# Causal attention with score matmuls over 75 rows, three small chunks first, and operands kept and loaded by halves of the sequence

## The chip, the cores and the metric

The kernel runs on the eight cores of one Trainium2 chip. Each core computes the whole of this stage for one sequence of 1024 positions (four sequences, two cores for each). On a core five engines work side by side and wait for each other through semaphores: TensorE (PE, with its weight loads as PEld), VectorE (DVE), ScalarE (ACT), GpSimd (POOL) and SyncE (SP), which here issues every DMA. The metric is the device time in microseconds of the slowest core.

## The reference

A chain of eight layers on `x` of shape (4, 1024, 128). The fifth is causal attention with 16 heads of 8 dimensions on the layer-normed input, all of it in float32:

```python
Q, K, V = (heads(WQ), heads(WK), heads(WV))          # (B, 16, 1024, 8)
score = jnp.einsum('bhqd,bhkd->bhqk', Q, K) / jnp.sqrt(8)
score = score + mask                                  # -inf above the diagonal
score = score - jnp.max(score, axis=-1, keepdims=True)
score = jnp.exp(score)
score = score / jnp.sum(score, axis=-1, keepdims=True)
out = jnp.einsum('bhqk,bhkd->bhqd', score, V)
return out.transpose(0, 2, 1, 3).reshape(B, S, E) @ WO
```

The other seven layers (a state-space scan, two routed feed-forward layers, band attention, a larger scan, two local transformers) are the same in both kernels.

## The kernel before

**Tiling.** The 16 heads are four groups of four; the 1024 query positions are two halves of 512. A *chunk* is one group and one half, (group, half). A chunk of half 0 has 4 query tiles and 4 key tiles of 128, one of half 1 has 4 query tiles and 8 key tiles. `CausalOrder.CHUNKS` (L1218) sets their order.

**Operands.** Q and K in float32 are each split into three bfloat16 parts (`parts`: ACT L1652 and L1648, DVE L1694, POOL L1485). A product of 3 by 3 parts over 8 dimensions takes 72 contraction rows, which `QK` holds per group, q and k. Rows 96 to 98 hold the negated row maximum (three parts, on the q side) against ones (on the k side); the rest of rows 72 to 127 is zero, written by four DMAs from `c_pads` (L1362). Group 0 gets its rows on PE by 16 *picks* (L1531: selection matmuls over the three parts, copied to `QK` by ACT and DVE). Groups 1 to 3 go through DRAM: SP writes the parts of a group (`keep`, L1458 and L1459) and reads them back spread over the 72 rows (`load_round`, q at L1400 and k at L1403).

**Two passes per chunk.** First pass: a *score step* is up to four matmuls into one PSUM bank (L1556, with the mask added on the diagonal tile at L1559), and one DVE maximum over it (L1731). There are 152 such steps, 11 in a chunk of half 0 and 27 in one of half 1; three banks take turns, so PE can be three steps ahead of DVE. After a chunk's last score step DVE joins the maxima (L1736); two score steps later comes the *turn*: PE transposes the maxima (L1564), DVE negates and splits them into three parts (L1738 to L1720), and SP sends the three parts to rows 96 to 98 (`maxima`, L1453). Second pass: the scores again, transposed, with the maximum already subtracted (L1594, three other banks), the exponential on ACT (L1676), the diagonal cut by POOL (L1499), and per key tile the *values* product (L1610, float32, four heads in four column strips of bank 6 or 7 by half). At a chunk's end ACT copies that bank out (L1667), PE transposes it and DVE divides by the row sum (*normal*, L1578 and L1743 to L1746).

**What sets the order.** `CausalOrder.lay` places the steps of PE one after the other by its own guesses of the time of a step on each engine; ACT, POOL and DVE follow in the same order. Nothing is reordered at run time: a PE instruction that waits holds up all that stands behind it. The first step of a second pass waits until the maxima of its chunk have landed, the first score step of a group until its rows are loaded, and the first of all for the picks and for `cleared`, which counts the four pad DMAs and the mask:

```python
pe.wait_ge(cleared.sem, cleared.at(16 * CLEARED))
...
if kt == 0 and heads[0] == 0:
    pe.wait_ge(peaks_in.sem, peaks_in.at(16 * PARTS * (c + 1)))
```

SP's queue is written out by hand (L1441 to L1471), and SP also runs in order.

Of the kernel before, what the change touches and what calls it, by code (L numbers as in the profile page):

```python
# [1211 lines left out]
class CausalOrder:  # L1212
# [5 lines left out]
    CHUNKS = [(0, 0), (0, 1), (1, 0), (1, 1), (2, 0), (2, 1), (3, 1), (3, 0)]  # L1218
# [36 lines left out]
    def lay(self, stream):  # L1255
# [5 lines left out]
        while s < len(stream) or j < len(self.seconds) or t < len(self.tiles) or normals_due:  # L1261
# [29 lines left out]
            elif what == "second":  # L1291
# [6 lines left out]
                act = max(act, pe + 0.25, value_end[tile - 4] + 0.2 if tile >= 4 else 0.0) + 0.2 + cols * 0.00084  # L1298
                act_end.append(act)
                j += 1  # L1300
            else:
# [3 lines left out]
                else:  # L1305
# [3 lines left out]
                    cost = 0.15 + cols * 0.00104 if step[0] == "score" else 1.5  # L1309
# [4 lines left out]
                ring_end.append(dve)  # L1314
# [6 lines left out]
def causal_attention(k):  # L1321
# [15 lines left out]
    PEAK = 96  # L1337
# [11 lines left out]
    VS = k.zpart(0).rearrange("p j (h e) -> p j h e", h=IN)  # L1349
# [15 lines left out]
    kept_q = nc.dram_tensor("causal_parts_q", (GROUPS, HALVES, PARTS, IN * HD, BANK), BF16).ap()  # L1365
    kept_k = nc.dram_tensor("causal_parts_k", (GROUPS, PARTS, IN * HD, SEQ), BF16).ap()

    def q_columns(h, t, count=IN * BANK):
# [9 lines left out]
    written = [k.count(f"causal_written{g}") for g in range(GROUPS)]  # L1378
    loaded = [k.count(f"causal_loaded{s}") for s in range(SLOTS)]
    peaks_in = k.count("causal_peaks_in")  # L1380
    with ExitStack() as mem:
# [10 lines left out]
        low = sb("low", [IN * PER_HALF, 2, P])  # L1392
# [12 lines left out]
        CH = [(c, m) for c in range(TOK // BANK) for m in range(2)]  # L1405
        PICKS = [(c, m, h) for c in range(HALVES) for m in range(2) for h in range(IN)]
# [1939 lines left out]
```

## Time and profile before

| | |
|---|---|
| median of 3 runs | 940.28 us (939.91 to 963.3) |
| the profiled execution's own time | 938.91 us |
| its span (slowest core, core 4) | 937.2 us |
| span of the other cores | 925.0 to 935.2 us |
| busy over the span | PE 710.6, DVE 602.3, ACT 429.1, POOL 417.2 us |
| causal attention, from its layernorm to its last addition | 217.5 to 395.1 us of the span |
| first score step on PE, last turn on DVE | 243.5, 362.0 us |

Times in the rows are microseconds from the start of the span of core 4. Matmul ends are modelled, so a busy PE isn't a PE at its peak. A number in brackets at the end of a timeline row is the idle time before it and what ended it.

### The profile page before, as it was taken

How to read it: one execution, taken by the hardware profiler on the slowest of the kernel's cores; microseconds unless marked ns; L12 is line 12 of the kernel's file. 1: busy time of each engine (PE TensorE's matmuls, PEld its weight loads, DVE VectorE, ACT ScalarE, POOL GpSimd, SP SyncE). 2: the span in 40 equal slices, each digit the busy share in tenths (PEclk: the TensorE clock that was granted, in tenths of full speed). 3: DMA queues.
4: the chain of work that ended last, by engine and by line, in shares of the span. 5: the costliest groups of instructions: out<-in, count | busy, mean ns of one | idle time of the engine just before them, and what ended most of it. 6: DMA issues, size and time to landing. Idle time of an engine off the chain costs nothing. (4 is left out here: it accounts for less than half of the span.)

```text
span 937.2 us, 14556 instructions; the slowest of 8 cores (925.0 to 937.2 us)
## 1 busy us (share of the span) xinstructions
PE 710.6 (76%) x5084; PEld 406.8 (43%) x5084; DVE 602.3 (64%) x1227; ACT 429.1 (46%) x854; POOL 417.2 (45%) x358
## 2 busy tenths in 40 slices
PE   3388687777679999869887898766566666888776
PEld 1011355454333343336665577542223333575465
DVE  4499534634499894277746585448899957747523
ACT  4544123323236667447643575436433414644542
POOL 3297202203011231379803785121699729814821
PEclk9689989987899999999989899989598898999888
DMA  5872000005611000011100011001466311100110
GB/s 151 259 199 67 11 1 23 12 1 125 153 53 53 2 2 2 25 41 37 36 13 13 12 36 37 1 17 48 159 202 211 102 54 23 36 13 12 24 24 12
DMA packets 19246, 53.85 MB, mean 57 GB/s; under 512 B 4223, under 2 KB 7231, under 8 KB 18223
## 3 DMA queue, kind: packets, MB, share of 16 engines
q1 hardware_dynamic: 19175, 52.94, 19.9%
q8 instruction: 41, 0.67, 0.3%
q14 instruction: 30, 0.25, 0.1%
HBM read 44.00 MB, written 1.64 MB: 49 GB/s over the span
## 5 line engine op out<-in xcount | busy, mean ns | idle before, releaser
L1731 DVE TENSOR_REDUCE causal_peak_parts<-psum 128x1 f32<-128x512 f32 (+3 forms) x152 | 91.0, 653 | 18.8 <-PE psum L1559 15.0
L1676 ACT ACTIVATE arena<-psum 128x512 f32<-128x512 f32 (+1 forms) x152 | 76.3, 583 | 40.2 <-PE psum L1594 40.0
L2497 POOL TENSOR_TENSOR arena<-arena,w_minus_half 128x16 f32<-128x16 f32 x27 | 78.6, 2910 | 34.2 <-DVE arena L2350 34.2
L1499 POOL TENSOR_SCALAR_AFFINE_SELECT arena<-arena 128x128 f32<-128x128 f32 (+2 forms) x88 | 30.2, 345 | 121.0 <-ACT arena L1676 117.5
L987 POOL TENSOR_TENSOR arena<-arena 128x1024 f32<-128x1024 f32 (+1 forms) x32 | 73.9, 2335 | 20.4 <-POOLq L680 13.8
L2240 ACT ACTIVATE arena<-psum,arena 128x128 f32<-128x128 f32 x208 | 56.6, 383 | 56.4 <-DVE arena L2366 56.4
L1986 PE MATMUL psum<-weights_layers,arena 128*128 128x512 f32 x108 | 59.1, 674 | 17.4 <-DVE arena L2339 10.1
L1556 PE MATMUL psum<-arena 128*128 128x512 bf16 (+3 forms) x192 | 57.9, 347 | 10.6 <-DMA causal_mask<-in_c_causal 6.2
L982 ACT ACTIVATE psum<-arena,weights_later 128x1024 f32<-128x1024 f32 x32 | 35.7, 1118 | 54.2 <-DVE arena L1016 52.3
L2492 POOL TENSOR_TENSOR arena<-arena 128x1024 f32<-128x1024 f32 x23 | 54.1, 2354 | 7.6 <-DVE arena L2339 7.6
L3255 PE MATMUL psum<-w_identb 128*128 128x512 bf16 x162 | 44.6, 429 | 12.5 <-PEq L581 3.8
L2506 POOL TENSOR_TENSOR arena<-arena 128x1024 f32<-128x1024 f32 x27 | 51.3, 1901 | 3.8 <-POOL arena L2500 3.5
L2358 DVE COPY arena<-psum 128x512 f32<-128x512 f32 x26 | 18.0, 691 | 53.9 <-PE psum L2003 53.7
L1594 PE MATMUL psum<-arena 128*128 128x512 bf16 (+3 forms) x192 | 50.0, 333 | 2.6 <-ACT arena L1676 2.4
L1016 DVE TENSOR_TENSOR_SCAN arena<-psum,arena 128x644 f32<-128x644 f32 x32 | 49.7, 1553 | 0.0
L216 POOL TENSOR_TENSOR ln_rstd<-ln_var,w_minus_half 128x4 f32<-128x4 f32 x16 | 16.3, 1016 | 72.6 <-DVE ln_var L141 72.6
L953 PE MATMUL psum<-arena,m_sel 96*128 96x132 bf16 x64 | 17.4, 362 | 40.7 <-DVE arena L1024 29.8
L971 PE MATMUL psum<-arena,weights_first 128*128 128x512 f32 (+1 forms) x128 | 47.4, 499 | 0.8 <-DVE arena L1024 0.8
L2735 POOL TENSOR_SCALAR arena<-arena 128x2 f32<-128x2 f32 (+2 forms) x11 | 2.1, 192 | 103.1 <-DVE arena L2695 103.1
L2215 ACT ACTIVATE arena<-psum 128x1024 f32<-128x1024 f32 x27 | 28.3, 1049 | 38.6 <-PE psum L1986 38.6
L317 POOL TENSOR_TENSOR arena<-arena 128x1024 f32<-128x1024 f32 (+1 forms) x17 | 37.6, 2220 | 14.8 <-DMA arena<-scan_rows_small 14.8
L347 DVE TENSOR_TENSOR_SCAN arena<-psum,arena 128x1024 f32<-128x1024 f32 x16 | 36.5, 2284 | 7.7 <-POOL arena L317 7.6
(367 smaller groups left out, 1744.0 us busy)
## 6 DMA issues: line engine op xcount, KB each, us to landing
arena<-scan_rows_large SPq DMA_DIRECT2D x32, 512.0 KB, 4.4
arena<-scan_rows_small SPq DMA_DIRECT2D x32, 256.0 KB, 4.3
arena<-arena SPq DMA_DIRECT2D x54, 130.0 KB, 2.4
arena<-in_c_pads SPq DMA_DIRECT2D x4, 896.0 KB
weights_layers<-in_pack_layers SPq DMA_DIRECT2D x1, 3378.0 KB, 20.8
weights_later<-in_pack_later SPq DMA_DIRECT2D x1, 2094.5 KB, 12.3
arena<-causal_parts_q SPq DMA_DIRECT2D x9, 192.0 KB
arena<-causal_parts_k SPq DMA_DIRECT2D x9, 192.0 KB
```

Source lines behind the costliest of these rows:

```text
L971: mm = pe.matmul(bank[6 + c][:, span], k.ident, weight[:, i % 2, c * BANK:(c + 1) * BANK][:, span], start=False, stop=i % J == J - 1, skip ...
L987: pool.tensor_tensor(inputs[i % 4][:, span], lane(k, i % LANES)[:, span], DU[:, i // J, span], ALU.mult).then_inc(input_up.sem, 1)
L1016: dve.tensor_tensor_scan(state[:, i % 2, PRE:], decay(i)[:, PRE:], inputs[i % 4][:, PRE:], carry[:, i % 2:i % 2 + 1], ALU.mult, ALU.add).t ...
L1556: mm = pe.matmul(o, QK[:, r, 0, q_columns(hh, qt * P, P)], QK[:, r, 1, col + part_of * BANK:col + part_of * BANK + size], start=True, stop ...
L1594: mm = pe.matmul(o, QK[:, r, 1, col + kt * P:col + (kt + 1) * P], QK[:, r, 0, q_columns(hh, lo, size)], start=True, stop=True)
L1676: act.activation(probs_of(t)[:, heads[0]:heads[0] + len(heads), lo - half * BANK:hi - half * BANK], place, ACT.Exp, scale=SCALE).then_inc( ...
L1731: dve.tensor_reduce(part[:, heads[0]:heads[0] + len(heads), qt, part_of:part_of + 1].rearrange("p h a -> p (h a)"), place[:, 0:len(heads) ...
L1986: mm = pe.matmul(bank[pair_of(i) + m], columns(i), w["wqkv"][:, m * INNER:(m + 1) * INNER], start=True, stop=True)
L2240: e = act.activation(PR[:, s, h, :], two(3)[:, h * P:(h + 1) * P], ACT.Exp, bias=LOW[:, s, h:h + 1])
L2492: pool.tensor_tensor(COS[s4], COS[s4], SIN[s4], ALU.add).then_inc(ready2.sem, 1)
L2497: pool.tensor_tensor(RN[:, s4, :], SS[:, s4, :], k.minus_half[:, 0:2 * HEADS], ALU.pow).then_inc(rn_in.sem, 1)
L2506: pool.tensor_tensor(heads, heads, RN[:, s4, :].unsqueeze(2).broadcast_to([P, 2 * HEADS, HD]), ALU.mult).then_inc(rot.sem, 1)
```

## The change

- `PEAK` is row 72 instead of 96, `USED` is 75: the score matmuls of both passes take rows 0 to 74 of `QK` instead of all 128. The pads are 3 rows instead of 56.
- The chunks go (0,0), (1,0), (2,0), (0,1), (1,1), (2,1), (3,1), (3,0) instead of (0,0), (0,1), (1,0), (1,1), (2,0), (2,1), (3,1), (3,0).
- Only half 0 of group 0 is picked (8 picks, all ahead of the first score step); half 1 of group 0 goes through DRAM like the others. `keep` and `load_round` become `keep(g, half)` and `load_half(r, half)`: one store of q and k together, and per half one load for q and three for k. There are 7 half-loads instead of 3 rounds.
- `lay` counts a maximum at 0.08 instead of 0.15 us beside its columns, with 0.08 added for its result, and an exponential at 0.05 instead of 0.2, with 0.12 added.
- A turn on DVE is four operations instead of five, and SP sends each part as soon as it is there.
- The values are copied for each chunk into one of two buffers instead of for each group into one.
- ACT waits for the stores to DRAM at the third key tile instead of ahead of all exponentials.

```diff
-    CHUNKS = [(0, 0), (0, 1), (1, 0), (1, 1), (2, 0), (2, 1), (3, 1), (3, 0)]
+    CHUNKS = [(0, 0), (1, 0), (2, 0), (0, 1), (1, 1), (2, 1), (3, 1), (3, 0)]
...
-                act = max(act, pe + 0.25, value_end[tile - 4] + 0.2 if tile >= 4 else 0.0) + 0.2 + cols * 0.00084
-                act_end.append(act)
+                act = max(act, pe + 0.25, value_end[tile - 4] + 0.2 if tile >= 4 else 0.0) + 0.05 + cols * 0.00084
+                act_end.append(act + 0.12)
...
-                    cost = 0.15 + cols * 0.00104 if step[0] == "score" else 1.5
+                    cost = 0.08 + cols * 0.00104 if step[0] == "score" else 1.5
...
-                ring_end.append(dve)
+                ring_end.append(dve + 0.08)
...
-    PEAK = 96
+    PEAK = ROWS
+    USED = ROWS + PARTS
...
-            sp.dma_start(QK[ROWS:P, s, :, :], k.dram["c_pads"]).then_inc(cleared.sem, 16)
+            sp.dma_start(QK[ROWS:USED, s, :, :], k.dram["c_pads"]).then_inc(cleared.sem, 16)
...
-        def load_round(sp, r):
-
-            sp.wait_ge(written[r].sem, written[r].at(48))
+        def load_half(sp, r, half):
+
+            sp.wait_ge(written[r][half].sem, written[r][half].at(16))
+            cols = columns(0, half * BANK)
+            of_q = kept[r, half, 0].rearrange("c (e h) t -> (c e) (h t)", e=HD)
+            sp.dma_start(QK[0:ROWS, r, 0, cols], of_q.unsqueeze(0).broadcast_to([PARTS, PARTS * HD, IN * BANK])).then_inc(loaded[r][half].sem, 16)
             for a in range(PARTS):
-                rows = slice(a * PARTS * HD, (a + 1) * PARTS * HD)
-                sp.dma_start(QK[rows, r, 0, :].rearrange("p (n x) -> p n x", n=HALVES),
-                             kept_q[r].rearrange("n c (e h) t -> (c e) n (h t)", e=HD)).then_inc(loaded[r].sem, 16)
-                of_part = kept_k[r, a].rearrange("(e h) t -> e (h t)", e=HD)
-                sp.dma_start(QK[rows, r, 1, :], of_part.unsqueeze(0).broadcast_to([PARTS, HD, GROUP])).then_inc(loaded[r].sem, 16)
+                of_part = kept[r, half, 1, a].rearrange("(e h) t -> e (h t)", e=HD)
+                sp.dma_start(QK[a * PARTS * HD:(a + 1) * PARTS * HD, r, 1, cols],
+                             of_part.unsqueeze(0).broadcast_to([PARTS, HD, IN * BANK])).then_inc(loaded[r][half].sem, 16)
...
-                keep(1)
-                keep(2)
-                load_round(sp, 1)
-                keep(3)
+                for half in range(HALVES):
+                    for count in (first, second, third):
+                        sp.wait_ge(count.sem, count.at(2 * half + 2))
+                    if half == 0:
+                        for g in range(1, GROUPS):
+                            keep(g, 0)
+                        load_half(sp, 1, 0)
+                load_half(sp, 2, 0)
+                for g in range(GROUPS):
+                    keep(g, 1)
                 maxima(0)
-                load_round(sp, 2)
+                load_half(sp, 0, 1)
                 maxima(1)
-                load_round(sp, 3)
-                for g in range(2, len(CHUNKS)):
+                load_half(sp, 3, 0)
+                load_half(sp, 1, 1)
+                maxima(2)
+                load_half(sp, 2, 1)
+                load_half(sp, 3, 1)
+                for g in range(3, len(CHUNKS)):
                     maxima(g)
...
-                            mm = pe.matmul(o, QK[:, r, 0, q_columns(hh, qt * P, P)], QK[:, r, 1, col + part_of * BANK:col + part_of * BANK + size],
+                            mm = pe.matmul(o, QK[0:USED, r, 0, columns(hh, qt * P, P)], QK[0:USED, r, 1, columns(hh, part_of * BANK, size)],
...
-                for n in range(len(PICKS) // 2):
+                for n in range(len(PICKS)):
                     pick(n)
...
-                        if picks and at > 2:
-                            pick(picks.pop(0))
...
-                    dve.tensor_copy(lowb[:, 0, :], low[:, 0, :]).then_inc(split.sem, 1)
...
+                    dve.tensor_scalar(lowb[:, 0, :], maxima, -1.0, None, ALU.mult).then_inc(split.sem, 1)
```

On SP, the queue from the mask to the second set of maxima. Before (L1458, L1459 store the parts, L1400 and L1403 load q and k, L1453 sends maxima):

```order
L1443 DMA causal_mask<-in_c_causal 128x128
L1458 DMA causal_parts_q<-arena 32x3x512 x2
L1459 DMA causal_parts_k<-arena 32x3x1024
L1458 DMA causal_parts_q<-arena 32x3x512 x2
L1459 DMA causal_parts_k<-arena 32x3x1024
L1400 DMA arena<-causal_parts_q 24x2x2048
L1403 DMA arena<-causal_parts_k 24x1x4096
```

and now from the first half-load to the fourth set of maxima (L1454 stores, L1401 and L1404 load q and k, L1450 sends maxima):

```order
L1401 DMA arena<-causal_parts_kept 72x1x2048
L1404 DMA arena<-causal_parts_kept 24x1x2048 x3
L1454 DMA causal_parts_kept<-arena 32x6x512 x4
L1450 DMA arena<-causal_low_parts 1x16x128 x3
L1401 DMA arena<-causal_parts_kept 72x1x2048
L1404 DMA arena<-causal_parts_kept 24x1x2048 x3
L1450 DMA arena<-causal_low_parts 1x16x128 x3
L1401 DMA arena<-causal_parts_kept 72x1x2048
L1404 DMA arena<-causal_parts_kept 24x1x2048 x3
L1401 DMA arena<-causal_parts_kept 72x1x2048
L1404 DMA arena<-causal_parts_kept 24x1x2048 x3
L1450 DMA arena<-causal_low_parts 1x16x128 x3
```

One q load covers all 72 rows where three covered 24 each; the maxima of chunks 0, 1 and 2 stand behind two, three and five half-loads, where those of chunk 0 and 1 stood behind one and two rounds and those of chunk 2 behind the third.

On PE, the first step of the second pass of chunk 2 (in each piece the row that reads 128x512 alone, right ahead of the turn L1564 before, and right behind the 256-column score steps L1569 and L1572 now). Before:

```order
L1594 MATMUL psum<-arena 128x256 x2
L1556 MATMUL psum<-arena 128x256
L1559 MATMUL psum<-causal_mask,w_identb 128x128
L1556 MATMUL psum<-arena 128x256
L1559 MATMUL psum<-causal_mask,w_identb 128x128
L1594 MATMUL psum<-arena 128x128 x4
L1594 MATMUL psum<-arena 128x512
L1564 MATMUL psum<-weights_first,causal_top 16x128
```

Now:

```order
L1606 MATMUL psum<-arena 128x128 x4
L1569 MATMUL psum<-arena 128x256
L1572 MATMUL psum<-causal_mask,w_identb 128x128
L1569 MATMUL psum<-arena 128x256
L1572 MATMUL psum<-causal_mask,w_identb 128x128
L1606 MATMUL psum<-arena 128x512
```

Between the turn of chunk 2 and this row there stood 27 score steps; now there are 8.

On PE, what stands behind the last turn (chunk 7). Before:

```order
L1564 MATMUL psum<-weights_first,causal_top 16x128
L1594 MATMUL psum<-arena 128x384 x2
L1610 MATMUL psum<-arena,Z 32x512 x4
L1594 MATMUL psum<-arena 128x256 x4
L1594 MATMUL psum<-arena 128x128 x4
L1610 MATMUL psum<-arena,Z 32x384 x4
```

Now (L1577 is the turn, L1606 the second pass, L1622 the values):

```order
L1577 MATMUL psum<-weights_first,causal_top 16x128
L1606 MATMUL psum<-arena 128x512 x2
L1622 MATMUL psum<-arena 32x512 x4
L1606 MATMUL psum<-arena 128x512 x3
L1622 MATMUL psum<-arena 32x512 x4
L1606 MATMUL psum<-arena 128x384 x4
L1622 MATMUL psum<-arena 32x512 x4
L1606 MATMUL psum<-arena 128x256 x4
L1606 MATMUL psum<-arena 128x128 x4
L1622 MATMUL psum<-arena 32x384 x4
```

Behind the last score step there are now 50 exponentials and 18 values tiles, where there were 43 and 16.

## Rows read from the trace of the kernel before

**Rows 1.** Stretches: span, busy us (instructions) by engine, granted clock, DMA share, GB/s.

```profile
core 4: us, PE busy (x) PEld busy (x) DVE busy (x) ACT busy (x) POOL busy (x), PEclk, DMA share, GB/s
243.50:249.50 6.00, 5.98 (x28) 3.72 (x29) 2.70 (x5) 1.16 (x2) 0.00 (x0) 0.52 0.53 126
249.50:262.00 12.50, 10.20 (x52) 4.39 (x51) 10.51 (x22) 3.49 (x6) 0.00 (x0) 0.90 0.27 81
262.00:300.00 38.00, 34.47 (x225) 13.11 (x224) 34.27 (x67) 19.33 (x37) 6.12 (x19) 0.94 0.19 63
300.00:340.00 40.00, 39.62 (x312) 16.92 (x310) 36.56 (x76) 25.42 (x51) 11.25 (x32) 1.00 0.01 3
340.00:361.00 21.00, 20.89 (x159) 8.38 (x156) 18.21 (x37) 12.62 (x25) 2.91 (x8) 1.00 0.01 1
361.00:389.70 28.70, 27.03 (x210) 9.56 (x209) 4.38 (x13) 23.41 (x49) 11.12 (x32) 1.00 0.01 2
281.40:293.60 12.20, 12.16 (x74) 4.46 (x73) 11.15 (x23) 8.48 (x16) 0.00 (x0) 0.92 0.31 100
```

**Rows 2.** Waits, 243 to 395 us: waiter, for whom, total us, times, longest.

```profile
ACT arena L1676 <- PE psum L1594: 40.0, 34, 8.2
PE psum L1556 <- DMA causal_mask<-in_c_causal: 6.2, 1, 6.2
```

**Rows 3.** Timeline: start, duration, engine, line, operation, [idle before, released by].

```profile
230.53 2.27 POOL L1485 TENSOR_TENSOR arena<-arena 128x512 bf16<-128x512 f32 x2 [0.59 <-ACT arena L1648]
...
237.32 0.69 DVE L1703 CAST arena<-psum 72x512 bf16<-72x512 f32 x1 [0.61 <-PE psum L1531]
...
243.52 0.27 PE L1556 MATMUL psum<-arena 128*128 128x128 bf16 x1 [6.24 <-DMA causal_mask<-in_c_causal]
...
244.64 1.91 DVE L1731 TENSOR_REDUCE causal_peak_parts<-psum 128x4 f32<-128x512 f32 x3 [6.63 <-PE psum L1559]
...
256.93 0.27 DVE L1738 TENSOR_SCALAR causal_low<-psum 16x128 f32<-16x128 f32 x1
...
362.03 0.28 DVE L1738 TENSOR_SCALAR causal_low<-psum 16x128 f32<-16x128 f32 x1 [0.66 <-PE psum L1564]
```

**Rows 4.** Groups by line and shape, 217 to 400 us: count, busy, mean ns, idle before.

```profile
L1731 DVE TENSOR_REDUCE causal_peak_parts<-psum 128x1 f32<-128x512 f32 x96 | 61.0, 681 | 6.8 <-PE psum L1559 3.3 <-PE psum L1556 2.6
...
L1731 DVE TENSOR_REDUCE causal_peak_parts<-psum 128x1 f32<-128x384 f32 x32 | 16.2, 546 | 4.8 <-PE psum L1559 4.8
...
L1712 DVE CAST causal_low_parts<-causal_low 16x128 bf16<-16x128 f32 x8 | 1.8, 220 | 0.8
```

**Rows 5.** DMA stretches: the last column is GB/s, the one before it the share.

```profile
245.20:246.50 1.30, 1.30 (x7) 0.75 (x6) 1.30 (x3) 0.00 (x0) 0.00 (x0) 0.50 0.69 145
...
254.70:257.00 2.30, 1.37 (x5) 0.32 (x5) 2.14 (x5) 0.34 (x1) 0.00 (x0) 1.00 0.19 78
```

**Rows 6.** DMA issues, and maxima from issue to landing.

```profile
arena<-in_c_pads SPq DMA_DIRECT2D x4, 896.0 KB
...
260.87 0.77 SPq L1403 DMA_DIRECT2D arena<-causal_parts_k  x1
...
286.67 1.81 SPq L1453 DMA_DIRECT2D arena<-causal_low_parts  x3
...
DMA to landing us min/median/max: 1.6/1.7/6.8
```

**Rows 7.** Weight loads of 96 rows (another stage) and of 128 rows.

```profile
L953 PEld LDWEIGHTS psum<-arena,m_sel x64: 95/99/151, 661.7 to 752.5; 96*128 96x128 bf16 x64
...
L1594 PEld LDWEIGHTS psum<-arena 128*128 128x128 bf16 x192 | 16.3, 99 | 27.0 <-ACT arena L1676 18.4 <-issue 2.6 <-DMA arena<-causal_low_parts 0.3
```

**Rows 8.** Timeline of one key tile behind the last score step: values, exponentials, values.

```profile
371.51 1.07 PE L1610 MATMUL psum<-arena,Z 128*32 128x512 f32 x8
...
372.94 2.06 ACT L1676 ACTIVATE arena<-psum 128x512 f32<-128x512 f32 x4 [0.33 <-PE psum L1594]
...
373.91 1.06 PE L1610 MATMUL psum<-arena,Z 128*32 128x512 f32 x8
```

More of the change, by code:

```diff
@@ L1377, in causal_attention @@
      peak, split, inverse, ready) = [k.count("causal_" + n) for n in names]
-    written = [k.count(f"causal_written{g}") for g in range(GROUPS)]
-    loaded = [k.count(f"causal_loaded{s}") for s in range(SLOTS)]
+    written = [[k.count(f"causal_written{g}_{half}") for half in range(HALVES)] for g in range(GROUPS)]
+    loaded = [[k.count(f"causal_loaded{g}_{half}") for half in range(HALVES)] for g in range(GROUPS)]
+    LOADS = 16 * (1 + PARTS)
     peaks_in = k.count("causal_peaks_in")
@@ L1443, in _ @@
                 sp.dma_start(mask[:, :], k.dram["c_causal"]).then_inc(cleared.sem, 16)
-                for count in (first, second, third):
-                    sp.wait_ge(count.sem, count.at(len(CH)))
                 def maxima(g):
                     r, half = CHUNKS[g]
-                    sp.wait_ge(split.sem, split.at(4 * g + 4))
                     for a in range(PARTS):
-                        into = QK[PEAK + a:PEAK + a + 1, r, 0, q_columns(0, half * BANK)].rearrange("a (p c) -> a p c", p=IN * PER_HALF)
+                        sp.wait_ge(split.sem, split.at(PARTS * g + a + 1))
@@ L1453, in maxima, with keep @@
+                        into = QK[PEAK + a:PEAK + a + 1, r, 0, columns(0, half * BANK)].rearrange("a (p c) -> a p c", p=IN * PER_HALF)
                         sp.dma_start(into, lowb[:, a, :]).then_inc(peaks_in.sem, 16)
-                def keep(g):
+                def keep(g, half):
                     rows = slice(g * IN * HD, (g + 1) * IN * HD)
-                    for half in range(HALVES):
-                        sp.dma_start(kept_q[g, half].rearrange("a q t -> q a t"), parts[rows, 0, :, half * BANK:(half + 1) * BANK]).then_inc(written[g].sem, 16)
-                    sp.dma_start(kept_k[g].rearrange("a q t -> q a t"), parts[rows, 1]).then_inc(written[g].sem, 16)
@@ L1499, in cap_probs @@
                     pool.affine_select(place, place, [[0, len(heads)], [1, P]], ALU.is_ge, 0.0, base=0, channel_multiplier=-1).then_inc(capped.sem, 1)
+                pool.wait_ge(ready.sem, ready.at(4))
+                for vs in VS:
+                    pool.memset(vs[:, :, :, HD:HD + 1], 1.0).then_inc(ready.sem, 1)
                 values(0)
-                ends = {max(t for t, (c, _) in enumerate(TILES_OF) if CHUNKS[c][0] == r): r for r in range(GROUPS - 1)}
+                values(1)
+                ends = {t: c for c, t in enumerate(order.last_tile[0:-2])}
                 for kind, at in order.pe:
@@ L1506, in _ @@
                     elif kind == "values" and at in ends:
-                        values(ends[at] + 1)
+                        values(ends[at] + 2)
             @block.tensor
@@ L1530, in pick @@
                     for a in range(PARTS):
-                        mm = pe.matmul(bank[4 + n % 4][0:ROWS, :], PICK[:, m, a, h, :], parts[:, m, a, c * BANK:(c + 1) * BANK],
+                        mm = pe.matmul(bank[4 + n % 4][0:ROWS, :], PICK[:, m, a, h, :], parts[:, m, a, 0:BANK],
                                        start=a == 0, stop=a == PARTS - 1)
                     mm.then_inc(pick_up.sem, 1)
-                ring = [0]
+                ring, arrived = [0], [(0, 0)]
                 def enter(n):
@@ L1609, in values @@
                     for hh in range(IN):
-                        mm = pe.matmul(bank[6 + half][STRIP * hh:STRIP * (hh + 1), at:], VS[:, kt, hh, :],
+                        mm = pe.matmul(bank[6 + half][STRIP * hh:STRIP * (hh + 1), at:], VS[c % 2][:, kt, hh, :],
                                        probs_of(t)[:, hh, at:], start=kt == 0, stop=kt == 4 * half + 3)
@@ L1628, in _ @@
                     elif kind == "ring":
-                        if picks and at > 2:
-                            pick(picks.pop(0))
-                        if full[at] == ("score", order.last_score[0] + 1):
-                            while picks:
-                                pick(picks.pop(0))
-                            wait_picked(pe, len(PICKS))
                         ring_step(at)
@@ L1679, in _ @@
                 act.wait_ge(third.sem, third.at(len(CH)))
-                for count in written[1:]:
-                    act.wait_ge(count.sem, count.at(48))
                 for kind, at in order.act:
```

86 lines of the change are left out of this document (43 added, 43 removed).

## The prediction

> **What bounds the kernel now.** I read the stretches first, then the waits, then the timeline at the places the stretches point to. Before 262 us the stage starts up: PE stands idle for 6.24 us in front of its first score step because the mask and the pads, which share one counter, have not landed [rows 2, 3], and runs the next 6 us at a granted clock of 0.52, the 1.2 GHz level [rows 1]. Between the first turn (256.93) and the last (362.03, [rows 3]), 105.1 us, VectorE's maxima set the pace: from 262 to 361 DVE is busy 34.27 + 36.56 + 18.21 = 89.0 of 99 us, while ACT waits for PE (40.0 us in all, [rows 2]) and PE's busy time only shows that it streams into a full ring of banks. Behind the last turn DVE has 4.38 us of work and ACT 23.41 of 28.7 [rows 1]: there PE and ACT finish the remaining second passes together. So a change pays in three places: how early the first turn comes, how long it is from first to last turn, and how much is left behind the last.
>
> **The sum, against the profiled execution's own time of 938.91 us** (span 937.2; the median of the runs is 940.28, 1.4 above it).
>
> *Start.* The pads shrink from 896 KB in each of four DMAs [rows 6] to 3/56 of that, 192 KB together, 2.5 us even at the 78 GB/s of [rows 5], and are issued long before the last pick copy ends at 237.32 + 0.69 = 238.0 [rows 3]. That copy becomes the last thing that the first score step waits for. From first score step to first reduce it took 244.64 − 243.52 = 1.1 us at the low clock; I take 0.9, so the first reduce comes at 238.9 instead of 244.64, **−5.7**. Then 13 reduces to the first turn, nine of 512 columns at 0.635 and four of 384 at 0.506 [rows 4], 7.7 us, and 0.4 for joining: 247.0. Before, eight picks and their copies stood between those reduces and it took until 256.93. First turn: **−9.9**.
>
> *First to last turn.* Four small terms. (a) One DVE operation of 0.22 us [rows 4] less in each of seven turns: −1.5. (b) DVE's idle time, 10.0 us of 99 [rows 1], should shrink, because the planner's new guesses put 7 exponentials and 2 values tiles behind the last score step that stood ahead of it. Bounds 0 and −6; I take −2.0, near 0, because PE already is the busier engine there by its rows. (c) The first second pass starts right behind the half-load of (2,0), whose maxima stand behind it: +1.0, between 0 and one whole half-load less what PE still has in its ring. (d) The maxima of chunk 2, the one large term.
>
> (d) in steps. A half-load moves 576 KiB into 72 rows of q and 72 of k. The k loads of before, which have the form of all four new loads (a threefold repeat ahead of 24 rows), ran at 78 GB/s and a share of 0.19, three of sixteen engines [rows 5]. At that rate a half-load takes 7.6 us, and they queue behind one another on the same three. The chain starts when POOL has split half 0 (its first operation of that row ends at 230.53 + 1.14 = 231.7, [rows 3]), an issue of 0.77, a landing of 1.7 and another issue of 0.77 later [rows 6]: about 235.2. Five half-loads stand ahead of the maxima of chunk 2: 5 × 7.6 = 38.0; four stores of 192 KiB, spread over sixteen engines at 26 GB/s each, 1.9; gaps 1.0. The maxima start at 276.1 and land 1.7 later, at 277.8. PE comes to the second pass of chunk 2 much earlier: the turn of chunk 2 follows the first by 22 reduces at (61.0 + 16.2)/128 = 0.60 [rows 4], two turns of about 1.4, and 2 to 3 us idle: 266. Eight reduces more, 5.1, and a normal: DVE has nothing left at 271.7. It restarts half a us after the landing, at 278.3: 6.6 us idle. Behind the waiting PE instruction stand the score steps (DVE starves) and all values products (ACT follows). PE idles 6 to 8 us, as long as it did ahead of 243.52; after that it got 0.52 for 6 us [rows 1], and there one score step of 512 columns needs more than a reduce, so I add 1.4. Together **+8.0**. For orientation: before, the slowest set of maxima landed after 6.8 us, against 1.7 in the median [rows 6], for the same reason (round 3's k loads stood ahead of it), but there 27 score steps lay between turn and second pass and covered it; now 8 do.
>
> From first to last turn: 105.1 − 1.5 − 2.0 + 1.0 + 8.0 = 110.6, last turn at 357.6 instead of 362.03.
>
> *Tail.* Behind the last score step 7 exponentials and 2 values tiles more. PE's work alone, 2 tiles of 1.07 and seven steps of about 0.2, is 3.4; a key tile takes 373.91 − 371.51 = 2.40 with its four exponentials [rows 8], two of them 4.8. I take **+4.5**.
>
> *Net.* −9.9 + 5.5 + 4.5 = +0.1: **939.0** of own time, 940.4 as a median.
>
> *Priced at nothing.* 75 rows instead of 128: a weight load of 96 rows takes 99 ns like one of 128 [rows 7], and the columns that stream are the same. The eight ACT and DVE copies of the dropped picks are counted in the first turn. ACT's wait for the stores comes at its third key tile, some 15 us after they are issued; without that cover ACT has 40 us of waiting to spend [rows 2]. Values copies on POOL are double-buffered and POOL is busy 6.12 of 38 us [rows 1]. Three chunks in a row now share one bank for values, so PE waits for ACT's copy of it: 0 to 4 us, hidden while DVE paces. Sending each part of the maxima as soon as it is ready saves at most two operations of 0.22 for each chunk, on a landing that is late only in (d).
>
> **The price of the half-load** decides the sign. The sum has no stall at 6.3 us or less, and each 0.1 us above that costs 0.5. From below: before's q loads ran at a share of 0.69 (eleven engines) and 145 GB/s [rows 5]; with q spread like that only 288 KiB and a share of the rest stay on the three, 4.8 us. From above: round 3 took 12.2 us at 100 GB/s [rows 1], in which each of the three engines carried 192 KiB of k and 48 of q, 19.7 KiB a us: at that pace 9.8 us. I take 7.6 because the new q load has the k loads' form. The Trainium skill ("DMA: Bandwidth & Descriptors", Rules for kernel authors) states that an outermost dimension smaller than 16, a leading zero-stride broadcast for instance, confines the whole DMA to that many engines. The share of 0.19 in [rows 5] agrees; by that rule this change puts q on three engines too, the 7.6 of the sum, where a q load spread over eleven would give 932.4.
>
> **Rivals.**
> *B, no stall.* The half-loads take 6.3 us or less, or the score phase before it runs slower than I count, so that PE arrives late. For it: 0.69 in [rows 5] for a q load of the same bytes. Against it: the form of the new load. Own time 939.0 − 8 = 931.0, median 932.4; if DVE's idle time falls by all 6 us as well, 928.4. Chance 0.25.
> *C, slower.* Loads queue longer. Place: PE's first second-pass step of chunk 2, waiting for the maxima on SP's queue. From 7.6 to 9.8 the wait grows by 5 × 2.2 = 11 us: 951.4; it is slower than before from 7.6 us on. For it: the 19.7 KiB a us of round 3, and the maxima landing of 6.8 us. Against: there two kinds of load ran together. 945 to 951, chance 0.17.
> *D, the rows count.* If matmul time went by rows, 75 of 128, PE would fall behind DVE and ACT everywhere; DVE would still pace, and only the tail could shrink, toward ACT's 23.41 of 28.7: −5, median 935. Equal weight loads [rows 7] speak against it. Chance 0.03.
> *A, as summed:* 936 to 945, chance 0.55.
>
> **From these to the numbers.** The forecast is A's, 940.5. The range 930 to 949 leaves out the lower end of B (about 0.06) and the upper of C (about 0.06), and some of what I have not thought of. A measurement of this kernel can tell about 2% (18.8 us) from no change; 921.5 lies below even B with every gain, 959 above C's end: faster 0.02, same 0.95, slower 0.03.
>
> **What would show it.** The wait for the mask gone and the first reduce near 239; first turn near 247. DMA share near 0.19 without a break from 235 to 290. One wait of PE for the maxima, 6 to 8 us, between 268 and 279, with a low granted clock behind it, and the slowest maxima landing in about 10 us instead of 6.8. Last turn near 357.6, 4 us earlier than before, and the stage ending where it did. I am wrong if that wait is missing (B), if DMA stretches show eight or more engines busy in the loads, or if the tail behind the last turn isn't 4 us longer.

## The result: slower by 1.4%, where no change was forecast

The median is 952.78 us (950.06 to 956.07) against 940.1 us for the kernel before, ratio 1.0142, interval 1.0100 to 1.0184. Forecast were 940.5 us and a range of 930 to 949. The profiled execution took 950.06 us; its spans are 942.4 to 948.4 us, 945.6 us on core 4, which is read here because the rows of before are core 4's. Over the slowest span PE is busy 729.0 us, DVE 600.4, ACT 425.3 and POOL 420.0. In many executions of any of these kernels some cores run the whole stage at a lower granted clock (0.81 on cores 4 and 5 of warm75), so below a stage is read on the other cores alone, the *full-clock cores*, and a ratio over whole executions says less than the stage does.

The timeline of core 4 after the change, at the places of [rows 3] (L1709 the last copy of a pick, L1569 the first score step, L1735 the first reduce, L1718 the first operation of the first and of the last turn):

```profile
238.98 0.69 DVE L1709 CAST arena<-psum 72x512 bf16<-72x512 f32 x1 [0.61 <-PE psum L1542]
...
239.92 0.22 PE L1569 MATMUL psum<-arena 75*128 75x128 bf16 x1 [0.98 <-DVE arena L1709]
...
240.65 0.69 DVE L1735 TENSOR_REDUCE causal_peak_parts<-psum 128x4 f32<-128x512 f32 x1 [0.98 <-PE psum L1572]
...
248.77 0.27 DVE L1718 TENSOR_SCALAR causal_low_parts<-psum 16x128 bf16<-16x128 f32 x1
...
370.02 0.28 DVE L1718 TENSOR_SCALAR causal_low_parts<-psum 16x128 bf16<-16x128 f32 x1 [0.49 <-PE psum L1577]
```

The wait of 6.24 us for mask and pads is gone, as forecast, and the first turn comes at 248.8 instead of 256.9. But from first to last turn it now takes 121.3 us instead of 105.1, where 110.6 were forecast. The last values (the products that end the stage on PE) end at 401.2, against 389.7.

Where those 121.3 us go stands in the stretches of core 4 after the change (columns as in [rows 1]):

```profile
core 4: us, PE busy (x) PEld busy (x) DVE busy (x) ACT busy (x) POOL busy (x), PEclk, DMA share, GB/s
239.90:244.20 4.30, 3.55 (x27) 1.73 (x28) 3.55 (x7) 0.00 (x0) 0.00 (x0) 0.99 0.41 127
244.20:253.80 9.60, 8.62 (x40) 3.58 (x38) 8.94 (x20) 0.00 (x0) 0.00 (x0) 0.50 0.37 123
253.80:256.60 2.80, 0.01 (x1) 0.00 (x0) 1.14 (x3) 0.00 (x0) 0.00 (x0) 0.50 0.17 58
256.60:268.00 11.40, 11.35 (x52) 4.53 (x52) 4.72 (x10) 6.33 (x11) 3.18 (x10) 0.50 0.20 69
268.00:279.20 11.20, 11.04 (x92) 4.90 (x88) 9.75 (x21) 6.12 (x13) 3.81 (x12) 1.00 0.20 80
279.20:282.50 3.30, 0.02 (x1) 0.02 (x2) 1.22 (x3) 0.25 (x1) 0.87 (x2) 0.87 0.19 78
282.50:295.20 12.70, 12.70 (x56) 4.90 (x56) 6.05 (x11) 5.36 (x10) 3.14 (x10) 0.50 0.19 78
295.20:305.50 10.30, 8.15 (x63) 3.25 (x61) 9.91 (x22) 1.68 (x3) 1.45 (x3) 0.99 0.03 10
305.50:315.70 10.20, 10.07 (x35) 3.67 (x35) 6.63 (x11) 4.56 (x8) 0.00 (x0) 0.50 0.00 0
315.70:370.00 54.30, 53.58 (x370) 20.09 (x367) 49.47 (x97) 31.47 (x62) 8.36 (x24) 1.00 0.01 2
370.00:401.20 31.20, 29.68 (x229) 10.17 (x229) 3.53 (x10) 25.96 (x54) 11.59 (x34) 1.00 0.01 1
```

Read PEclk against the two busy columns. Three stretches, called *dips* below, run at 0.50, the 1.2 GHz level: 244.2 to 268.0, 282.5 to 295.2 and 305.5 to 315.7. In their full parts PE is busy throughout (11.35 of 11.40, 12.70 of 12.70, 10.07 of 10.20) and DVE is not (4.72, 6.05 and 6.63): there PE at half clock, not DVE, sets the pace. The second dip follows a wait of PE, the first began ahead of one and goes on behind it, the third follows none. The kernel before has the same kind of dip between its turns (core 4, columns as above), but it is short:

```profile
259.70:263.00 3.30, 3.30 (x11) 1.15 (x11) 3.30 (x6) 0.27 (x1) 0.00 (x0) 0.52 0.30 68
...
276.00:280.00 4.00, 2.31 (x15) 0.92 (x16) 3.76 (x12) 0.00 (x0) 0.00 (x0) 0.99 0.01 1
280.00:283.60 3.60, 3.60 (x13) 1.50 (x14) 3.45 (x7) 1.03 (x2) 0.00 (x0) 0.54 0.36 104
```

PE streams there as it does after the change, and 3.3 and 3.6 us later the clock is back. That difference, 3.5 against 10 to 24 us, had no place in the prediction.

Of the forecast wait, two lines of the timeline of core 4 after the change, one of its waits and the landing of its maxima (7.8 us against the 6.8 of [rows 6]):

```profile
256.65 1.04 PE L1606 MATMUL psum<-arena 75*128 75x512 bf16 x2 [2.84 <-DMA arena<-causal_low_parts]
...
282.48 0.61 PE L1606 MATMUL psum<-arena 75*128 75x512 bf16 x1 [3.29 <-DMA arena<-causal_low_parts]
...
PE psum L1606 <- DMA arena<-causal_low_parts: 6.1, 2, 3.3
...
DMA to landing us min/median/max: 1.6/2.2/7.8
```

PE waits twice, for the maxima of chunk 0 and of chunk 2.

### The profile page after: what moved, and what is told of

The parts are those of the page before. It is cut to its first block and busy times, and to the rows that moved or that the text cites. A ratio compares the mean times of both kernels' runs of the same rounds, so it can differ in the third digit from the quotient of the medians.

```text
span 948.4 us, 14516 instructions; the slowest of 8 cores (942.4 to 948.4 us)
## 1 busy us (share of the span) xinstructions
PE 729.0 (77%) x5060; PEld 410.7 (43%) x5060; DVE 600.4 (63%) x1219; ACT 425.3 (45%) x846; POOL 420.0 (44%) x364
## 5 line engine op out<-in xcount | busy, mean ns | idle before, releaser
L1735 DVE TENSOR_REDUCE causal_peak_parts<-psum 128x1 f32<-128x512 f32 (+3 forms) x152 | 91.1, 654 | 25.8 <-PE psum L1572 21.5
L1506 POOL TENSOR_SCALAR_AFFINE_SELECT arena<-arena 128x128 f32<-128x128 f32 (+2 forms) x88 | 30.2, 345 | 124.1 <-ACT arena L1684 121.3
L1569 PE MATMUL psum<-arena 75*128 75x512 bf16 (+3 forms) x192 | 63.2, 377 | 4.6 <-DVE causal_peak_parts L1735 3.1
L1606 PE MATMUL psum<-arena 75*128 75x512 bf16 (+3 forms) x192 | 54.3, 360 | 9.7 <-DMA arena<-causal_low_parts 7.9
L3258 PE MATMUL psum<-w_identb 128*128 128x512 bf16 x162 | 46.7, 445 | 12.3 <-PEq L2828 3.8
L953 PE MATMUL psum<-arena,m_sel 96*128 96x132 bf16 x64 | 17.1, 357 | 41.0 <-DVE arena L1024 30.1
L2050 PE MATMUL psum<-weights_first,arena 128*128 128x128 f32 x208 | 28.4, 280 | 15.6 <-ACT arena L2243 15.6
```

What stands on the lines that cost most here:

```text
L1569: mm = pe.matmul(o, QK[0:USED, r, 0, columns(hh, qt * P, P)], QK[0:USED, r, 1, columns(hh, part_of * BANK, size)], start=True, stop=True)
L1606: mm = pe.matmul(o, QK[0:USED, r, 1, columns(hh, kt * P, P)], QK[0:USED, r, 0, columns(hh, lo, size)], start=True, stop=True)
L1735: dve.tensor_reduce(part[:, heads[0]:heads[0] + len(heads), qt, part_of:part_of + 1].rearrange("p h a -> p (h a)"), place[:, 0:len(heads) ...
```

## The experiments

Theory R: matmuls over 75 rows leave the clock low where those over 128 raise it. Theory W: rows don't matter, the waits and the stretches of score steps alone lower it. Later theory L was added: half-loads on three engines are what PE waits for. In the table, us on full-clock cores: first score step to first turn, first to last turn, last turn to last values (the range over these cores, or one value where they agree within 0.5). The last column is the ratio to the kernel before over whole executions, where there is one.

| kernel | to first turn | first to last turn | behind | ratio to before |
|---|---|---|---|---|
| before | 12.1 to 13.4 | 104.5 to 105.2 | 27.7 | 1 |
| the change | 8.4 to 9.1 | 121.2 to 124.1 | 31.2 | 1.0142 |
| before75 | 10.7 | 113.3 | 27.7 | 1.0005 (0.9954 to 1.0056) |
| before99 | 10.7 | 108.6 | 27.7 | 0.9971 (0.9926 to 1.0016) |
| before_split | 10.7 | 113.0 to 113.7 | 27.7 | 1.0049 (1.0000 to 1.0097) |
| rows128 | 12.3 to 13.0 | 113.6 to 114.5 | 31.2 | 1.0245 (1.0170 to 1.0321) |
| maxima_first | 9.2 to 10.2 | 120.6 to 123.1 | 31.2 | 1.0228 (1.0114 to 1.0341) |
| both | 13.4 to 14.1 | 114.7 to 116.9 | 31.2 | 1.0208 (1.0041 to 1.0375) |
| spread | 8.4 | 107.9 to 110.3 | 31.2 | 1.0042 (0.9995 to 1.0089) |
| spread128 | 14.0 to 14.6 | 101.6 to 102.2 | 31.2 | 1.0052 (0.9998 to 1.0106) |
| warm75 | 8.6 | 100.7 to 111.1 | 31.2 | 0.9845 (0.9761 to 0.9929) |
| warm128 | 8.6 | 100.7 to 102.3 | 31.2 | 0.9849 (0.9800 to 0.9898) |
| oldcost | 8.4 | 108.8 to 110.6 | 28.4 | none |
| warm128old | 8.6 | 102.3 to 103.1 | 28.4 | none |
| warm_slow | 8.7 to 10.8 | 115.9 to 118.6 | 31.2 | 1.0109 (1.0029 to 1.0189) |
| best_again | 8.6 | 102.4 to 103.1 | 28.4 | 0.9898 (0.9834 to 0.9962) |

### Rows: rows128, before75, before99

```diff
 # rows128, on the change
-    USED = ROWS + PARTS
+    USED = P          # pads 56 rows again; groups 1 to 3 counted apart
```

> The changed kernel with score matmuls over 128 rows again (rows 75 to 127 zero; the pads of group 0 are waited for ahead of the first score step, the others ahead of the first step of group 1). Theory R (rows): matmuls over 75 rows leave TensorE at the 1.2 GHz level through stretches in which matmuls over 128 rows raise the clock, as in the trace of before, where dips end after 3 to 4 us; after the change they last 20, 13 and 10 us. Then the dips here shrink to 4 to 6 us, first to last turn falls from 121.2 us to about 109, and the time from 952.8 to about 942. Theory W (waits): the clock follows PE's waits and the stretches of score steps alone, whatever the rows: dips of 20, 13 and 10 us stay, first to last turn 120 to 122, time 952 to 955 (larger pads).

Measured: 113.9 instead of 121.5 us from first to last turn, between R's 109 and W's 120 to 122. The stretches of core 2, from PE's wait for chunk 2 on, and its waits:

```profile
281.00:285.40 4.40, 0.03 (x1) 0.00 (x0) 1.27 (x3) 0.30 (x1) 0.93 (x2) 0.99 0.19 78
285.40:292.00 6.60, 5.60 (x28) 1.91 (x29) 2.77 (x4) 2.13 (x4) 0.99 (x3) 0.50 0.19 79
292.00:340.00 48.00, 45.25 (x306) 16.88 (x304) 44.70 (x87) 23.42 (x47) 7.84 (x22) 1.00 0.04 14
...
PE psum L1608 <- DMA arena<-causal_low_parts: 8.4, 2, 5.4
PE psum L1571 <- DMA arena<-causal_parts_kept: 5.0, 1, 5.0
PE psum L1571 <- DMA causal_mask<-in_c_causal: 3.9, 1, 3.9
```

PE's two waits for maxima are there, 8.4 us and longer than the change's 6.1, but the clock is back 6.6 us after the second, not 12.7, and the third dip is gone. What the rows gave was paid again at the start: PE's first score step waits 3.9 us for the mask, which stands behind 3.6 MB of pads, and then 5.0 us for the half-load of (1,0), so the first turn comes 4 us later after the first score step. The time itself didn't fall (spans of 938.1 to 948.4 us on full-clock cores, 942.4 to 948.4 after the change); R is borne out in the stage, not yet in the sum.

```diff
 # before75, on the kernel before
-    PEAK = 96
+    PEAK = 72          # contraction over rows 0 to 74, pads of 3 rows
```

> The kernel before with that one part of the change: maxima in rows 72 to 74, score matmuls over 75 rows, pads of 3 rows. Both: the wait of 6.2 us for mask and pads goes, the first score step comes 4 to 6 us earlier. W: nothing else moves, time 934 to 937. R: dips behind score-only stretches last 10 us or more instead of 3 to 4; first to last turn grows from 105.1 to 112 to 120 us, time 942 to 950, slower than before.

Measured: 113.3 us instead of 104.9, and nothing else of the change is in that kernel. Core 2:

```profile
238.00:252.90 14.90, 11.81 (x73) 6.08 (x73) 11.96 (x24) 4.66 (x8) 0.00 (x0) 1.00 0.48 124
252.90:263.00 10.10, 9.76 (x35) 3.39 (x35) 6.63 (x11) 5.18 (x9) 2.35 (x8) 0.51 0.41 91
263.00:273.10 10.10, 8.62 (x75) 3.94 (x73) 9.34 (x21) 2.27 (x4) 1.46 (x3) 0.99 0.07 28
273.10:290.30 17.20, 16.43 (x57) 4.91 (x58) 11.16 (x24) 6.24 (x11) 0.00 (x0) 0.51 0.25 71
```

The two dips of before, 3.3 and 3.6 us long, are 10.1 and 17.2 us long with 75 rows, in the same places of the order. No wait of PE for a DMA stands ahead of them or anywhere between the turns. (That matters, since before_split, below, comes to the same 113 us by such a wait.) That is R without any help from the rest, and W falls as the whole explanation. The time stayed level (1.0005) where R expected it to rise: against the 8.4 us lost between the turns stand some 6 us by which the first turn comes earlier (mean over full-clock cores), and what is left is inside the interval.

```diff
 # before99, on the kernel before: rows 0 to 98, pads of 27 rows
+    QK[0:PEAK + 3, ...]   # both operands, both passes
```

> The kernel before with score matmuls over rows 0 to 98 and pads of 27 rows instead of 56, between the 75 and the 128 rows measured so far. If the clock goes by rows in steps of its own, first to last turn lies between 105 (as 128 rows) and 113.3 (as 75 rows); if 99 rows do as well as 128, 105, and the first score step comes about 4 us earlier, time about 936; if they do as badly as 75, 113 and about 943.

Measured: 108.6, between the two, on core 6 again without a wait of PE for a DMA between the turns; there the two dips last 10.5 and 7.0 us. Three row counts in one kernel give 104.9 (128), 108.6 (99) and 113.3 us (75).

### Waits and loads: maxima_first, both, spread, spread128

```diff
 # maxima_first: SP's queue behind the first half-load
-  load (2,0), maxima 0, load (0,1), maxima 1, load (3,0), load (1,1), maxima 2, ...
+  maxima 0, load (2,0), maxima 1, load (0,1), maxima 2, load (1,1), load (2,1), maxima 3, ...
```

> The changed kernel with SP's queue reordered: maxima of chunks 0, 1 and 2 ahead of the half-loads that come next, so that none of the three stands behind a load in flight of more than one half. Both theories: PE's waits for maxima of 2.9 and 5.0 us shrink below 1 us together, if no half-load comes late. W: the low clock at 285 to 298 goes with them, and a good part of that at 247 to 267: first to last turn 121.2 to about 107, time about 939. R: only the waits and the fall of the clock behind the second go, the stretches of score steps still drop the clock and it stays low for 10 us or more: first to last turn 111 to 114, time 943 to 946.

A miss for both theories: 121 us as after the change, 123 on one core. PE's waits for maxima went, and waits for the loads took their place (core 2):

```profile
PE psum L1570 <- DMA arena<-causal_parts_kept: 10.1, 3, 6.4
```

So it isn't the place in the queue. The loads themselves are too long for the time between two turns, and whichever stands behind pays.

> 128 rows and the reordered queue together. R: dips of at most 4 us, no waits for maxima, first to last turn about 102 to 104, time 933 to 936, faster than before. W: as the reordered queue alone, about 939 to 941.

Measured: 114.7 to 116.9, far from the 102 to 104 of R, with the first turn late as in rows128. Rows give their 5 to 6 us here as well, the reordering nothing.

```diff
 # spread: rows of a block of 24 go (dimension, part); six loads of 24 rows
-            of_q = ....unsqueeze(0).broadcast_to([PARTS, PARTS * HD, IN * BANK])
+            of_q = ....rearrange("c (e h) t -> e c (h t)", e=HD)
-                ... of_part.unsqueeze(0).broadcast_to([PARTS, HD, IN * BANK])
+                ... of_part.unsqueeze(1).broadcast_to([HD, PARTS, IN * BANK])
```

> The changed kernel, 75 rows, its order of loads and maxima kept, but the rows of a block of 24 ordered dimension by part, so that every load runs over 8 source rows first and the threefold repeat second (six DMAs of 24 rows a half-load instead of four). Theory now: the change lost 7 to 8 us of first to last turn through the rows (clock) and 6 to 8 through half-loads of 7.6 us on three engines (waits for maxima of chunk 0 and 2). Then the share of the DMA engines in the loads rises from 0.19 to about 0.5, a half-load takes about 3 us, PE's waits for maxima fall from 6 to 8 us to below 1, and first to last turn from 121.5 to 112 to 115 us; dips of the clock behind score-only stretches still last about 10 us. If loads were not what held it, 120 or more.

Measured: 107.9 to 108.8 on five of six full-clock cores, 110.3 on the sixth, better than expected. No wait of PE for maxima or loads is left; core 3:

```profile
244.40:261.50 17.10, 16.54 (x78) 7.16 (x77) 13.75 (x30) 5.74 (x10) 2.78 (x9) 0.50 0.37 102
261.50:292.20 30.70, 28.31 (x223) 11.90 (x219) 27.53 (x56) 13.61 (x27) 9.58 (x27) 1.00 0.24 79
292.20:302.40 10.20, 10.05 (x35) 3.73 (x35) 6.64 (x12) 4.56 (x8) 0.00 (x0) 0.50 0.00 0
...
DMA to landing us min/median/max: 1.6/1.7/2.5
```

The slowest maxima land in 2.5 us, and the dip behind the wait is gone with the wait; the dips of 17.1 and 10.2 us behind stretches of score steps alone are left, as R says. From 262 to 270 us, where only half-loads are in flight, the DMA share is 0.41 and the rate 138 GB/s, against 0.19 and 78 GB/s from 282.5 to 295.2 after the change.

> Both causes taken away: loads as in the run before, score matmuls over 128 rows, and the pads of a group counted by themselves, those of group 0 and the mask ahead of those of groups 1 to 3. Expected: first score step to first turn about 8.7 us, first to last turn 103 to 107 us, dips of at most 5 us, tail 31 us; the end of the stage 5 to 8 us earlier than before, time about 933 to 936. If a third cause is left (planner, order of chunks), first to last turn stays at 110 or more.

Measured: 101.6 to 102.2, below what was expected, so no third cause is left between the turns. But 128 rows cost their pads: the half-load of (1,0) came 6.2 us late behind them (core 2), the first turn 5.6 us later than in spread. From first score step to last values it takes 146.9 to 147.6 us, hardly better than spread's 147.5 to 149.8.

### Pads: before_split

```diff
 # on the kernel before: each group's pads have a count of their own
+ pads of group 0 first, then the mask, then the pads of groups 1 to 3
```

> The kernel before, 128 rows, with one thing changed: the pads of each group have a count of their own, and the first score step waits for those of group 0 and the mask alone, the others are issued behind the mask and waited for at the first step of their group. Expected: the wait of 6.2 us falls below 1 us, first score step about 5 us earlier, first to last turn 105 as before, time about 935.

A miss. The wait for the pads went and the first turn came earlier, but first to last turn grew to 113. Core 5, a wait of PE and two lines of SP's queue (L1360 sends the pads of groups 1 to 3, L1458 the first maxima):

```profile
PE psum L1600 <- DMA arena<-causal_low_parts: 8.7, 1, 8.7
...
224.45 1.36 SPq L1360 DMA_DIRECT2D arena<-in_c_pads  x3
...
249.51 2.43 SPq L1458 DMA_DIRECT2D arena<-causal_low_parts  x3
```

With the first turn earlier, the maxima of chunk 0 met the first round of loads, and PE waited 8.7 us for them instead of 6.2 for the pads. The pads now stand behind the mask; whether they delayed that round of loads too, no run separates. A wait at the start had covered a transfer.

### The clock held up: warm75, warm128, warm_slow

```diff
 # ahead of a score step with only score steps and turns within two places
+                        if alone:
+                            pe.matmul(out, ...512 columns, overwritten by the step...)
```

On spread loads and 75 rows, 20 score steps ahead of the first second pass and 5 by the fourth turn got the added matmul, not the 22 and 6 named below.

> The run with spread loads and 75 rows, and ahead of 25 score steps that have nothing but score steps within two places on either side (22 of them before the first second pass, 6 behind the fourth turn) one more matmul of 512 columns on 75 rows into the same bank, overwritten by the step. PE has the same columns to stream as in the run with 128 rows below. If the granted clock follows how long PE is busy and not the rows, the two runs agree: no dip at 240 to 260 nor at 288 to 301, first to last turn 102 to 104 in both. If it goes by rows (theory R), the dips stay here, 10 us and longer, and first to last turn is 108 to 112, not below the 108 of spread loads alone.

> As the run above, but the added matmul streams the identity against the identity, 128 rows, 512 columns. Theory R: the clock stays at the 2.4 GHz level through most of both stretches, first to last turn 102 to 105 with the 8.4 us of first score step to first turn kept; end of the stage some 5 us earlier than with spread loads alone, time about 932 to 935, below the kernel before. If rows don't matter here either, as the run above.

The stretches that were low in spread, of warm75 on a core that kept the clock (core 7) and on one that did not (core 0), then of warm128 (core 3):

```profile
250.00:260.00 10.00, 8.45 (x62) 3.95 (x61) 9.11 (x23) 4.96 (x10) 2.08 (x8) 1.00 0.26 82
260.00:290.00 30.00, 28.51 (x230) 12.17 (x223) 27.02 (x56) 13.93 (x28) 10.31 (x29) 1.00 0.26 81
290.00:306.00 16.00, 15.79 (x93) 5.10 (x91) 15.43 (x30) 8.76 (x17) 0.29 (x1) 1.00 0.00 0
```

```profile
250.00:264.00 14.00, 13.81 (x59) 6.28 (x60) 8.83 (x19) 5.74 (x10) 2.80 (x9) 0.53 0.20 63
...
291.00:306.00 15.00, 14.49 (x59) 5.54 (x57) 10.55 (x19) 4.57 (x8) 0.00 (x0) 0.54 0.01 2
```

```profile
246.00:256.00 10.00, 8.46 (x61) 4.04 (x62) 9.12 (x23) 4.89 (x10) 2.07 (x7) 1.00 0.26 82
...
285.00:302.00 17.00, 16.79 (x103) 5.75 (x102) 16.44 (x32) 8.76 (x17) 0.29 (x1) 1.00 0.00 1
```

Where the dips are gone, DVE is busy 15.43 of 16 us where it was 6.64 of 10.2. With matmuls of 128 rows added, no long dip is left on the four full-clock cores, which take 100.7 or 102.3 us. With 75 rows the six full-clock cores differ: 100.7 on two and 102.3 on one, without a long dip; 105.5 on two, where the first dip stays; and 111.1 on core 0, where both stay, as R expected (108 to 112). So my sharp form of R, that added work on 75 rows would not help, is wrong on three cores of six, half right on two and right on one: the same columns did on 75 rows, far less reliably, what they did on 128. Rows and columns both tell; how they combine is not settled by these runs. The two ratios, 0.985, rest on two executions of the kernel before (940.7 and 953.6 us); against the first alone, the 938.4 to 942.6 of these two kernels are level.

> The changed kernel with its slow half-loads and 75 rows, and only the added matmuls of 128 rows and 512 columns ahead of score steps that stand alone. If the low clock ahead of the first second pass and behind the fourth turn is what 75 rows cost, first to last turn falls from 121.5 to 113 to 115, as with 128 rows throughout; the waits for maxima of chunk 0 and 2 stay, 6 us or more together, longer if PE gets there sooner. If rows cost something in other places too, above 117.

Measured: 115.9 to 118.6, mostly between the two marks named. The third dip is gone (18.1 us from fourth to fifth turn instead of 22.4), the first two are not. Core 0:

```profile
252.90:263.40 10.50, 7.73 (x38) 3.65 (x38) 4.59 (x11) 5.74 (x10) 2.60 (x9) 0.54 0.20 68
263.40:277.00 13.60, 13.24 (x110) 5.51 (x102) 10.96 (x23) 6.90 (x14) 4.63 (x14) 0.98 0.20 74
277.00:281.00 4.00, 0.00 (x0) 0.00 (x0) 1.03 (x2) 0.06 (x1) 0.69 (x2) 1.00 0.19 77
281.00:294.30 13.30, 12.75 (x56) 4.93 (x56) 6.08 (x11) 5.36 (x10) 3.16 (x10) 0.50 0.19 79
```

On this core the clock stayed up until the first wait and fell in it; it fell again at the second. While the loads make PE wait, added work ahead of the wait doesn't keep the clock up behind it. Of the 13.5 us that spread loads return, PE's waits in this kernel are 6.6 to 8.0 (cores 7 and 0); the rest I put down to the low clock behind them.

### The planner's costs: oldcost, warm128old, best_again

> Spread loads, 75 rows, and the planner's costs of before (0.15 for a maximum, 0.2 for an exponential, nothing for their results). Behind the last score step stand 43 exponentials and 16 values tiles again. Expected: the tail falls from 31.2 to 27.7 us, first to last turn grows by less than that, 108 to 110; net 1 to 3 us faster. If the new costs paid for the longer tail, first to last turn grows by 3.5 or more.

Measured: tail 28.4 instead of 31.2, first to last turn 108.8 on three cores and 110.6 on one, against 107.9 to 108.8: net about 2 us better. The new costs moved more behind the last turn than they saved ahead of it.

> Spread loads, 75 rows, the added matmuls of 128 rows and the planner's old costs together, the candidate to beat both kernels. Expected: first score step to first turn 8.4, first to last turn 103 to 106, tail 27.7, stage 140 to 142 us from first score step to last values against 144.6 before and 161.5 after the change; first score step at 238 to 239 instead of 243; time about 930 to 932.

> Spread loads, 75 rows, added matmuls, the planner's old costs, in more rounds. From the stage on undisturbed cores (first score step to last values 139.9 us, 144.6 before; first score step 3 to 4 us earlier): 8 to 10 us below the kernel before on the same chip, ratio 0.989 to 0.992.

Core 0 of warm128old, up to the first turn, to the last, and the tail:

```profile
237.50:247.60 10.10, 8.71 (x66) 4.58 (x65) 8.18 (x15) 0.51 (x1) 0.00 (x0) 1.00 0.56 169
247.60:350.60 103.00, 97.73 (x710) 39.03 (x708) 93.27 (x186) 57.74 (x113) 21.68 (x63) 1.00 0.11 32
350.60:379.00 28.40, 26.69 (x207) 9.36 (x206) 3.52 (x10) 23.00 (x49) 10.93 (x32) 1.00 0.01 2
```

DVE is busy 93.27 of 103 us between the turns at a clock of 1.00: the bound of the kernel before is restored, with the earlier start kept. The stage takes 139.2 to 140.1 us from first score step to last values, 144.3 to 146.2 before. best_again, the same kernel, has a ratio of 0.9898 (0.9834 to 0.9962), inside the 0.989 to 0.992 expected: it beats both kernels, the one before by about 1%.

## Why the prediction was wrong

**The start** was right: first turn 8.2 us earlier on the same core, and the last pick copy starts 1.7 us later in this execution than in that of [rows 3], which makes 9.8 against 9.9. That is core 4, which had waited longest; counted from the start of the stage, the mean over all cores is 7.6.

**The rows, priced at nothing, are the first step that failed.** I read from [rows 7] that a weight load of 96 rows takes as long as one of 128, and that the same columns stream; both hold at a given clock (at full clock a weight load took 97 ns over 75 rows and over 128). But the granted clock is not the same: 8.4 us are lost in the kernel before with that part alone, 7.6 in the change (121.5 to 113.9), 6 with spread loads (108 to 102). I had a rival on rows, with the wrong sign: D let time shrink with the rows, and nothing asked what fewer rows do to the clock, though [rows 1] showed dips to 0.52 and their end.

**The half-load's price was about right; the aftermath of the wait is the second step that failed.** Where loads alone are in flight they run at a share of 0.19 and 78 GB/s, three of sixteen engines; with eight rows leading instead of the repeat, at 0.41. The Trainium skill ("DMA: Bandwidth & Descriptors", Rules for kernel authors) states that an outermost dimension smaller than 16 confines a DMA to at most that many engines. Both shares agree with it, since three engines of sixteen are 0.19 and eight are 0.50. The first half-load was issued at 235.9 (the terms of the prediction add up to 234.9, not the 235.2 it goes on with). PE's wait for chunk 2 came at the step that was forecast, 3.3 us on core 4 and 5.0 on core 3, where 6.6 were worked out: on core 4 the maxima let PE go on at 282.5, some 4.7 us later than the 277.8 of the sum, but PE, slowed by the first dip, came to the wait only at 279.2, some 8 us late. The wait (c) for the first maxima, 1.0 in the sum, was 2.8. What was far too small is the aftermath, 1.4 us: behind the wait stand 12.7 us at half clock in which DVE gets 6.05 us of work; at the 91% for which it is busy between 315.7 and 370.0, that takes 6.6, so some 6 us are lost. Together (c) and (d) stood at 9.0; taking the slow loads away gave back 13.5 at 75 rows and 11.9 at 128.

**The other terms fit in sum, not each.** 105.1 less (a) and (b) is 101.6; with both causes removed, spread128 takes 101.6 to 102.2, though no run measures (a) by itself. The tail is 3.5 us longer (4.5 forecast). oldcost takes the planner's part of it back: the new costs lengthen the tail by 2.8 and shorten first to last turn by about 1, not by the 2.0 of (b). The net loss of 2 is near the sum's 2.5.

**Of the rivals**, C's time of 951.4 lies near the 952.8 measured, but that is chance: its mechanism, half-loads of 9.8 us, did not occur. From first to last turn, 101.6 + 11.9 for the loads + 7.6 for the rows = 121.1 accounts for the 121.2 to 121.6 us measured on six of eight cores. The two prices are differences between these runs, so what the sum tests is only that nothing third is left; and they depend on each other, as the loads cost 13.5 at 75 rows and the rows 6 with spread loads.

One page of the Trainium skill bears on the aftermath: "TensorE: Matmul & The Clock Gate" (Loop structure matters more than you think) sets matmuls that follow each other closely against a loop that waits for a DMA ahead of each, after which PE runs at the lower level. The stretch behind 282.5 agrees. The same place counts a copy by DVE between matmuls as harmless, with the next matmuls following at once. Here they did not: ahead of 244.2 and of 305.5 PE ran score steps at DVE's pace (busy 3.55 of 4.30 and 8.15 of 10.30 us), and the clock fell with no DMA wait ahead of it.

## What to carry to other kernels

Read the granted clock as a resource of its own: when a change makes matmuls smaller, takes work from between them (the eight picks here, which no run tests alone) or adds a wait, ask at which stretches PE will be slack and what it costs if the clock falls there and PE becomes the bound. Price a new wait with its aftermath, not with its idle time alone. And ask of a transfer that is hidden whether it is hidden by the very wait that the change removes: in before_split the wait only moved to the next transfer, as it did in maxima_first, where the order of two transfers was changed.

## What the runs showed of the hardware

That the number of contraction rows, with columns and order unchanged, moves the granted clock: dips of 3.3 and 3.6 us at 128 rows became 10.1 and 17.2 us at 75. That a matmul whose result is thrown away can pay for itself: 25 of them of 512 columns and 128 rows took first to last turn from 108 to 101 or 102 us, and with 75 rows to anything from 101 to 111. And that loads of 24 rows with a threefold repeat ahead run at 78 GB/s on a share of 0.19, and with eight rows first at 138 GB/s on a share of 0.41, where six issues of about 0.7 us each take some 4 us a half-load.
